# Sums over all nodes in a two-layer graph kernel: from TensorE, chunk by chunk, to running totals on VectorE

## The chip, the cores and the metric

The kernel runs on one core of one Trainium2 chip. The time is device microseconds of one execution, from three runs of the unchanged kernel. A separate execution was recorded by the hardware profiler, and all rows below come from that one. The engines are TensorE (PE, with its weight loads shown as PEld), VectorE (DVE), ScalarE (ACT), GpSimd (POOL) and SyncE (SP), which here only starts transfers.

## The reference, cut to what matters

There are 50,000 nodes with 128 features and 25,000 edges. After a layer norm come two graph layers, and after those five steps of a gated recurrent unit over the same edges. Only the two graph layers matter here. Each one does this:

```
h, _ = sort_conv(x, edge_index, blank, W, b, cw, cb, a)   # = a * x + node_out, per node
mu  = h.mean(0)                                           # over all 50,000 nodes
var = h.var(0)
h   = (h - mu) / sqrt(var + 1e-5) * g + be
x   = x + h
```

So per layer two vectors of 128 numbers are needed, the sum of h and the sum of h squared over all nodes, and nothing can be normalised before both are complete.

## The kernel before, in words

The nodes are padded to 50,176 and go in 49 chunks (NCH) of 1024 nodes. A chunk is a tile of 128 partitions by 1024 values: eight nodes (RT) of 128 features in each partition. In the last chunk only the first LASTP partitions hold real nodes.

The program is a row of stages with a barrier of all engines between some of them: the first stage (layer norm and edge tables), then a block for graph layer 0, a block for graph layer 1, and the recurrent stages. Within a block each engine runs its list of steps in program order, and semaphores order the engines among each other. A layer's block has three parts:

- `convolve`: POOL gathers messages by indirect DMA (L721) and scatters the results (L729) into o_tab in DRAM; DVE sorts, PE mixes (L860), ACT moves the result out (L784).
- `statistics`, the part that is changed. SP loads a chunk of h_tab into `hb` and of o_tab into `ob` (L887, L892, L893), four buffers of each (SR = 4). DVE computes u = a * h + o in place of `ob` (L907, signal `s_u`). ACT squares u into one of two tiles `sq` (L938, signal `s_q`). PE multiplies an all-ones matrix by u and by its square (L948), two products of 512 columns each; they accumulate over all chunks in two PSUM banks, psU and psQ, and the last product of a chunk raises `s_pe`. For the last chunk the matrix is `ones_last`, which leaves out the partitions past the last node. SP waits for `s_pe` of the chunk four earlier before it loads a new one, ACT waits for `s_pe` of the chunk two earlier before it overwrites `sq`. At the end DVE folds the banks (L912) and computes scale and shift of 128 features in some ten short steps, with one square root on ACT.
- `apply0` or `apply1`: the normalisation of all 49 chunks (L2233, L2235, L2237, then L1050 in layer 0). It has its own loads from SP.

POOL works beside this. In layer 0 it starts 196 indirect gathers of a small table into `look` (L661) as soon as the scatters of `convolve` are started: 120 (LK0) in the list of `statistics`, the other 76 in that of `apply0`, with no wait between the two lists. After 16 of the 49 chunks of `apply0` DVE runs `slots()` (L1027 to L1040), which waits until all 196 have landed and then lets POOL start 126 indirect scatters (L658). The block ends when those and the last store have landed. In layer 1 POOL has 70 such scatters beside `statistics`, and then waits for the first chunk of `apply1`.

All indirect transfers of POOL read their indices from SBUF.

Of the kernel before, what the change touches and what calls it, by code (L numbers as in the profile page):

```python
# [8 lines left out]
ALU = mybir.AluOpType  # L9
# [4 lines left out]
P = 128  # L14
# [6 lines left out]
RT = 8  # L21
NCH = NPAD // (P * RT)
LASTP = (N - (NCH - 1) * P * RT) // RT
# [13 lines left out]
SR = 4  # L37
# [41 lines left out]
def build(nc, x, src, dst, conv, gru, out):  # L79
# [4 lines left out]
    def sb(name, shape, dt=F32, c=early):  # L84
        return c.enter_context(nc.sbuf_tensor(name, shape, dt))
# [9 lines left out]
    def stage_sem(name):  # L95
        in_stage.append(nc.alloc_semaphore(name=name))
        return in_stage[-1]
# [18 lines left out]
    node_tab = dram("node_tab", (NPAD, 2), I32)  # L116
    sort_tab = dram("sort_tab", (EPAD, 2), I32)

    with ctx:
# [4 lines left out]
        iota_p = sb("iota_p", [P, 1], F32, ctx)  # L124
        iota_w = sb("iota_w", [P, HI], F32, ctx)
        identb = sb("identb", [P, P], BF16)
        ones = sb("ones", [P, P])
        ones_last = sb("ones_last", [P, P])
        later = sb("later", [P, P])
# [58 lines left out]
        with c1:  # L188
# [103 lines left out]
            def _(dve):  # L292
# [66 lines left out]
                def edge_indices():  # L359
                    dve.wait_ge(s_dst, 16 * 11)  # L360
                    st.mark(nc.vector.tensor_copy(dstf[:], edge_dst[:]))
                    for at, e in ((src_at, edge_src[:, 0:EC]), (dst_at, edge_dst[:, 1:EC + 1])):
# [35 lines left out]
                st.mark(nc.vector.tensor_scalar(row0[:], ones[:], iota_p[:, 0:1], 0.0, ALU.mult, ALU.is_equal))  # L398
                st.mark(nc.vector.tensor_scalar(ones_last[:], ones[:], iota_p[:, 0:1], float(LASTP),
                                                ALU.mult, ALU.is_lt))  # L400
                dve.wait_ge(s_src, 16 * 4)
# [39 lines left out]
            def _(pe):  # L441
# [30 lines left out]

                pe.wait_ge(s_dv, 10)
                turned(0)
# [389 lines left out]

        def statistics(layer, c, banks, table, idx, cols, j0, j1, scatter):

            n = f"st{layer}_"
            s_in = [stage_sem(f"{n}in{i}") for i in range(SR)]
            s_u = stage_sem(n + "u")
            s_q = stage_sem(n + "q")  # L870
            s_pe = stage_sem(n + "pe")
            s_dv = stage_sem(n + "dve")
# [3 lines left out]
            ob = [sb(f"{n}o{i}", [P, RT * D], F32, c) for i in range(SR)]  # L876
            sq = [sb(f"{n}q{i}", [P, RT * D], F32, c) for i in range(2)]
            tot = sb(n + "tot", [P, 2, D], F32, c)
            var = sb(n + "var", [P, D], F32, c)
# [5 lines left out]
            def sync(sp, o_ready):  # L885
                for i in range(SR):
                    sp.dma_start(hb[i][:], hv[i]).then_inc(s_in[i], 16)  # L887
                o_ready(sp)
                for i in range(NCH):
                    if i >= SR:  # L890
                        sp.wait_ge(s_pe, i - SR + 1)
                        sp.dma_start(hb[i % SR][:], hv[i]).then_inc(s_in[i % SR], 16)  # L892
                    sp.dma_start(ob[i % SR][:], ov[i]).then_inc(s_in[i % SR], 16)  # L893

# [6 lines left out]
            def vector(dve):  # L901
                st = Steps(dve, s_dv)

                for i in range(NCH):
                    k = i % SR
                    dve.wait_ge(s_in[k], 32 * (i // SR + 1))
                    nc.vector.scalar_tensor_tensor(ob[k][:], hb[k][:], ab[layer][:, 0:1], ob[k][:],  # L907
                                                   ALU.mult, ALU.add).then_inc(s_u, 1)

                dve.wait_ge(s_pe, NCH)  # L910
                for q, ps in enumerate((psU, psQ)):
# [21 lines left out]
            def scalar(act):  # L933
                for i in range(NCH):
                    act.wait_ge(s_u, i + 1)
                    if i >= 2:
                        act.wait_ge(s_pe, i - 1)
                    nc.scalar.activation(sq[i % 2][:], ob[i % SR][:], ACT.Square).then_inc(s_q, 1)  # L938
                act.wait_ge(s_dv, 6)
                nc.scalar.activation(rt[:], var[:], ACT.Sqrt, bias=epsc[:, 0:1]).then_inc(s_rt, 1)  # L940

            def tensor(pe):
                for i in range(NCH):
                    w = ones_last if i == NCH - 1 else ones
                    for t, s, ps in ((ob[i % SR], s_u, psU), (sq[i % 2], s_q, psQ)):
                        pe.wait_ge(s, i + 1)
                        for q in range(2):
                            ins = nc.tensor.matmul(ps, w[:], t[:, 512 * q:512 * (q + 1)],  # L948
                                                   start=i == 0 and q == 0, stop=i == NCH - 1 and q == 1,
                                                   skip_group_check=True)  # L950
                    ins.then_inc(s_pe, 1)
# [316 lines left out]
        with c:  # L1268
# [3 lines left out]
                0, c, banks, rk_read)  # L1272
            st_vector, st_tensor, st_scalar, st_gpsimd, st_sync, st_in = statistics(0, c, banks, node_tab, src_at, look,
                                                                                   0, LK0, False)
# [39 lines left out]
        with c:  # L1314
            banks = psum_pairs(c, "l1_ps")
            cv_vector, cv_tensor, cv_scalar, cv_gpsimd, _, _, cv_scattered, cv_free, cv_small = convolve(1, c, banks, None)
            st_vector, st_tensor, st_scalar, st_gpsimd, st_sync, st_in = statistics(1, c, banks, sort_tab, sort_at, pair,
                                                                                   SO0, EC, True)
# [949 lines left out]
```

## Time and profile before

| | us |
|---|---|
| median of three runs | 5515.18 |
| lowest, highest | 5511.57, 5521.06 |
| span of the profiled execution (the page gives no other time of it) | 6564.5 |
| statistics of layer 0 in it, from 911 to 1294 us | 383 |
| statistics of layer 1 in it, from 2132 to 2368 us | 236 |
| busy in it: PE, DVE, ACT, POOL | 4257.9, 3845.9, 2733.4, 3376.4 |

The profiled execution is 1049 us longer than the median of the runs. A row of the timeline gives start, duration, engine, line, operation, output and inputs, shape and count; the bracket is how long the engine had been idle and what ended that. "issue" means that the profile shows nothing that the engine waited for, "remote" that a signal came for which no sender stands near in the profile.

### The profile page before, as it was taken

The page shows a single profiled execution, that of the slowest core. Times are in us where ns is not written, and L with a number is a line of the kernel's source. Part 1 is how long each engine was busy: PE and PEld are TensorE (multiplying, and loading weights), DVE is VectorE, ACT ScalarE, POOL GpSimd, SP SyncE. Part 2 cuts the span into 40 slices and gives each one's busy share as a digit, 9 for nine tenths or more (in the row PEclk, how much of TensorE's full clock was granted, in tenths as well). Part 3 has the DMA queues.
Part 4 walks back from the last instruction along what each step waited for, and adds up shares of the span by engine and source line. Part 5 has one row for each costly group of instructions (what it writes and reads, how often), then busy time and mean ns, then how long its engine had stood idle before and what let it go on. Part 6 is the DMA issues. An engine that isn't in the chain of part 4 may idle for free. (4 is left out here: it accounts for less than half of the span.)

```text
span 6564.5 us, 61506 instructions
## 1 busy us (share of the span) xinstructions
PE 4257.9 (65%) x15022; PEld 2341.7 (36%) x15022; DVE 3845.9 (59%) x7518; ACT 2733.4 (42%) x5325; POOL 3376.4 (51%) x3399
## 2 busy tenths in 40 slices
PE   8944352602344754343577899789889978884586
PEld 5612121300121333232344455455445544442333
DVE  8965530397564255564466676667667756652265
ACT  6822210222222134343476654664465456433432
POOL 8766677046666434544665600640262056556666
PEclk9966676855666877677799999999999999997699
DMA  6722231694111585654476654664465456664444
GB/s 217 256 97 88 80 117 46 238 307 153 40 41 38 195 246 164 179 170 132 140 205 192 213 183 138 201 199 166 150 217 193 138 187 202 214 189 135 123 144 145
DMA packets 628093, 1062.87 MB, mean 162 GB/s; under 512 B 105048, under 2 KB 258158, under 8 KB 627740
## 3 DMA queue, kind: packets, MB, share of 16 engines
q1 hardware_dynamic: 498972, 818.46, 38.6%
q0 software_dynamic: 100544, 163.41, 9.0%
q10 hardware_dynamic: 28224, 77.08, 3.0%
q8 instruction: 126, 2.06, 0.1%
q14 instruction: 227, 1.86, 0.1%
HBM read 599.34 MB, written 464.81 MB: 162 GB/s over the span
## 5 line engine op out<-in xcount | busy, mean ns | idle before, releaser
L1864 POOL DMA_INDIRECT r_G<-msg_tab,srow x784 | 739.6, 943 | 1324.9 <-DMA msg_tab<-r_m 895.0
L860 PE MATMUL l_ps<-cv_V,cv_cwi 128*128 128x448 f32 x896 | 478.3, 702 | 916.7 <-ACT cv_ob L784 457.4
L1254 POOL DMA_INDIRECT x_tab<-a_r,node_pos x392 | 379.6, 968 | 514.7 <-DVE a_r L1211 246.7
L860 PEld LDWEIGHTS l_ps<-cv_V,cv_cwi 128*128 128x128 f32 x896 | 220.4, 253 | 1174.7 <-issue 1161.6
L2113 DVE TENSOR_TENSOR agg<-r_psS,agg 128x128 f32 x980 | 281.7, 287 | 514.7 <-DMA st_o<-o_tab 324.7
L729 POOL DMA_INDIRECT o_tab<-cv_ob,put_idx x392 | 387.7, 989 | 271.9 <-ACT cv_ob L784 147.8
L1945 PE MATMUL r_psR<-r_hin,whh 128*128 128x512 f32 x882 | 463.5, 608 | 27.3 <-ACT r_r L2066 11.4
L1896 PEld LDWEIGHTS r_psM<-wmsg,r_hnew 128*128 128x128 f32 x2744 | 355.8, 195 | 339.5 <-DVE r_hnew L2177 219.1
L1896 PE MATMUL r_psM<-wmsg,r_hnew 128*128 128x128 f32 x2744 | 384.0, 284 | 133.4 <-DVE r_hnew L2177 126.2
L721 POOL DMA_INDIRECT cv_M<-h_tab,gat_src x392 | 373.9, 954 | 119.5 <-issue 119.5
L1181 PE MATMUL l_ps<-a_bmsg,row 128*128 128x512 f32 x196 | 152.5, 871 | 429.3 <-ACT cv_M L1137 271.6
L907 DVE SCALAR_TENSOR_TENSOR st_o<-st_h,ab,st_o 128x1024 f32<-128x1024 f32 x98 | 125.9, 1285 | 507.9 <-DMA st_o<-o_tab 453.2
L784 ACT ACTIVATE cv_ob<-l_ps,cbb 128x896 f32<-128x896 f32 x56 | 56.4, 1007 | 817.5 <-remote 670.4
L948 PE MATMUL l_ps<-st_q,ones 128*128 128x512 f32 x384 | 213.0, 683 | 211.4 <-issue 181.1
L1917 PE MATMUL r_psR<-r_oin,whh 128*128 128x512 f32 x290 | 189.4, 740 | 245.5 <-issue 156.0
L658 POOL DMA_INDIRECT sort_tab<-pair,sort_at x196 | 195.6, 998 | 277.6 <-DVEq L1040 214.1
L1945 PE MATMUL r_psZ<-r_hin,whh 128*128 128x512 f32 x642 | 330.4, 596 | 11.9 <-issue 3.9
L818 DVE COPY_PREDICATED l_ps<-l_ps,cv_M 128x896 f32<-128x896 int32 x56 | 61.5, 1099 | 452.3 <-ACT cv_M L762 399.7
L2129 DVE TENSOR_TENSOR r_m<-r_psM,bmsg 128x512 f32<-128x512 f32 x343 | 235.7, 687 | 150.7 <-remote 80.3
L938 ACT ACTIVATE st_q<-st_o 128x1024 f32<-128x1024 f32 x98 | 103.3, 1056 | 514.5 <-remote 168.6
L1971 PE MATMUL r_psS<-r_sel,r_G 128*128 128x128 f32 x1960 | 293.0, 298 | 28.2 <-DMA r_G<-msg_tab,srow 17.7
L2051 ACT ACTIVATE r_dist<-iota_w,lrank 128x128 f32<-128x128 f32 x980 | 310.0, 390 | 0.0
(292 smaller groups left out, 11307.7 us busy)
## 6 DMA issues: line engine op xcount, KB each, us to landing
r_hin<-ht_tab SPq DMA_DIRECT2D x441, 256.0 KB
msg_tab<-r_m SPq DMA_DIRECT2D x392, 256.0 KB
ht_tab<-r_hnew SPq DMA_DIRECT2D x343, 256.0 KB
o_tab<-o_blank SPq DMA_DIRECT2D x98, 512.0 KB, 6.0
st_h<-h_tab SPq DMA_DIRECT2D x98, 512.0 KB
st_o<-o_tab SPq DMA_DIRECT2D x98, 512.0 KB
r_oin<-ht_tab SPq DMA_DIRECT2D x161, 256.0 KB
i_x<-x_tab SPq DMA_DIRECT2D x49, 528.0 KB
```

Source lines behind the costliest of these rows:

```text
L721: pool.indirect_dma_start(M[i % CR][:, 1 + q, :], None, h_tab[layer], bass.IndirectOffsetOnAxis(ap=gat_src[:, j:j + 1], axis=0)).then_inc( ...
L729: pool.indirect_dma_start(o_tab[layer], bass.IndirectOffsetOnAxis(ap=put_idx[:, j:j + 1], axis=0), ob[i % OR][:, q, :], None, bounds_check ...
L860: ins = nc.tensor.matmul(psO[:, h, 0:HW], cwi[m][:], V[i % 2][m][:, HW * h:HW * (h + 1)], start=m == 0, stop=m == 3)
L948: ins = nc.tensor.matmul(ps, w[:], t[:, 512 * q:512 * (q + 1)], start=i == 0 and q == 0, stop=i == NCH - 1 and q == 1, skip_group_check=True)
L1254: pool.indirect_dma_start(x2_tab, bass.IndirectOffsetOnAxis(ap=node_pos[:, j:j + 1], axis=0), rb[i % RR][:, t, :], None).then_inc(s_out[i ...
L1864: pool.indirect_dma_start(G[g % GR][:, q, :], None, msg_tab[s % 3] if s else first_tab, bass.IndirectOffsetOnAxis(ap=at, axis=0)).then_inc ...
L1896: ins = nc.tensor.matmul(psM[:, t, :], hnew[k % 2][:, P * t:P * (t + 1)], wmsg[:], start=True, stop=True)
L1945: ins = nc.tensor.matmul(ps, whh[:, g * D:(g + 1) * D], hin[k % 3][:], start=True, stop=not edges)
L1971: nc.tensor.matmul(psS[g % 2][:, q, :], G[g % GR][:, q, :], sel[g % 2][:, q, :], start=True, stop=True).then_inc(s_sel, 1)
L2051: nc.scalar.activation(dist[:, q, :], iota_w[:, 0:SW], ACT.Abs, bias=lrank[:, TQ * i + q:TQ * i + q + 1]).then_inc(s_di, 1)
L2113: nc.vector.tensor_tensor(agg[:, bass.ds(at[q], SW)], psS[g % 2][:, q, :], agg[:, bass.ds(at[q], SW)], ALU.add).then_inc(s_ev, 1)
L2129: nc.vector.tensor_tensor(mb[k % 2][:], psM[:], other, ALU.add).then_inc(s_me, 1)
```

## The change

PE no longer sees every chunk. DVE keeps two running totals in SBUF, each a tile of 128 by 1024: `sums[0]` for u and `sums[1]` for its square. They lie in two tiles of `convolve` that are free by then. DVE clears them, and in each chunk it adds u to the one and the square of the chunk before to the other. The adds of the last chunk cover only its LASTP valid partitions, so `ones_last` goes. At the end PE runs two products of 512 columns on each total. The loads of `hb` wait for `s_u`; those of `ob` for the new signal `s_au` (u added) and for `s_q`; ACT waits for `s_aq` (square added) in place of `s_pe`.

```diff
-        ones_last = sb("ones_last", [P, P])
...
+            sums = [t[:, 0:RT, :].rearrange("p t f -> p (t f)") for t in spare]
...
                     if i >= SR:
-                        sp.wait_ge(s_pe, i - SR + 1)
+                        sp.wait_ge(s_u, i - SR + 1)
                         sp.dma_start(hb[i % SR][:], hv[i]).then_inc(s_in[i % SR], 16)
+                        sp.wait_ge(s_au, i - SR + 1)
+                        sp.wait_ge(s_q, i - SR + 1)
                     sp.dma_start(ob[i % SR][:], ov[i]).then_inc(s_in[i % SR], 16)
...
+                def squares(i):
+                    m = LASTP if i == NCH - 1 else P
+                    dve.wait_ge(s_q, i + 1)
+                    if i:
+                        dve.wait_ge(s_aq, i)
+                    nc.vector.tensor_tensor(sums[1][0:m, :], sums[1][0:m, :], sq[i % 2][0:m, :], ALU.add).then_inc(s_aq, 1)
+
+                for t in sums:
+                    nc.vector.memset(t, 0.0).then_inc(s_zero, 1)
+                dve.wait_ge(s_zero, 2)
                 for i in range(NCH):
-                    k = i % SR
+                    k, m = i % SR, LASTP if i == NCH - 1 else P
                     dve.wait_ge(s_in[k], 32 * (i // SR + 1))
                     nc.vector.scalar_tensor_tensor(ob[k][:], hb[k][:], ab[layer][:, 0:1], ob[k][:],
                                                    ALU.mult, ALU.add).then_inc(s_u, 1)
+                    if i:
+                        squares(i - 1)
+                    dve.wait_ge(s_u, i + 1)
+                    if i:
+                        dve.wait_ge(s_au, i)
+                    nc.vector.tensor_tensor(sums[0][0:m, :], sums[0][0:m, :], ob[k][0:m, :], ALU.add).then_inc(s_au, 1)
+                squares(NCH - 1)
-                dve.wait_ge(s_pe, NCH)
+                dve.wait_ge(s_pe, 2)
...
                     if i >= 2:
-                        act.wait_ge(s_pe, i - 1)
+                        act.wait_ge(s_aq, i - 1)
...
-                for i in range(NCH):
-                    w = ones_last if i == NCH - 1 else ones
-                    for t, s, ps in ((ob[i % SR], s_u, psU), (sq[i % 2], s_q, psQ)):
-                        pe.wait_ge(s, i + 1)
-                        for q in range(2):
-                            ins = nc.tensor.matmul(ps, w[:], t[:, 512 * q:512 * (q + 1)],
-                                                   start=i == 0 and q == 0, stop=i == NCH - 1 and q == 1,
-                                                   skip_group_check=True)
+                for t, s, ps in ((sums[0], s_au, psU), (sums[1], s_aq, psQ)):
+                    pe.wait_ge(s, NCH)
+                    for q in range(2):
+                        ins = nc.tensor.matmul(ps, ones[:], t[:, 512 * q:512 * (q + 1)], start=q == 0, stop=q == 1,
+                                               skip_group_check=True)
                     ins.then_inc(s_pe, 1)
```

Both calls of `statistics` pass `cv_free[4:6]` as `spare`, and the step that filled `ones_last` in the first stage (L399) goes with it.

## Rows read from the trace of the kernel before

**Rows 1.** The page's first line.
```profile
span 6564.5 us, 61506 instructions
```

**Rows 2.** Busy by stretch: window, length; PE, PEld, DVE, ACT, POOL; TensorE clock, DMA, GB/s.
```profile
911.00:1294.00 383.00, 199.78 (x392) 84.14 (x392) 67.00 (x59) 53.88 (x52) 192.73 (x196) 0.75 0.41 138
1181.00:1290.00 109.00, 107.79 (x244) 47.08 (x244) 38.02 (x31) 31.80 (x31) 0.00 (x0) 0.98 0.85 308
2132.00:2368.00 236.00, 185.45 (x392) 79.71 (x392) 66.23 (x56) 52.04 (x50) 71.83 (x71) 0.87 0.64 220
3600.00:4400.00 800.00, 709.65 (x2863) 401.57 (x2861) 543.33 (x1052) 471.82 (x915) 309.81 (x329) 0.99 0.59 188
```

**Rows 3.** Timeline of layer 0's statistics near their end, and the first normalisation.
```profile
1218.64 1.88 PE L948 MATMUL l_ps<-st_q,ones 128*128 128x512 f32 x4
1222.07 1.88 PE L948 MATMUL l_ps<-st_q,ones 128*128 128x512 f32 x4
...
1280.39 1.28 DVE L907 SCALAR_TENSOR_TENSOR st_o<-st_h,ab,st_o 128x1024 f32<-128x1024 f32 x1 [2.11 <-DMA st_o<-o_tab]
...
1287.30 1.88 PE L948 MATMUL l_ps<-st_q,ones_last 128*128 128x512 f32 x4
...
1294.25 1.29 DVE L2233 SCALAR_TENSOR_TENSOR l_ps<-ap_h,ab,l_ps 128x1024 f32<-128x1024 f32 x1
```

**Rows 4.** Timeline of layer 0's statistics while POOL gathers: one chunk.
```profile
1003.32 3.78 PE L948 MATMUL l_ps<-st_q,ones 128*128 128x512 f32 x4 [16.69 <-issue]
...
1024.57 0.32 SPq L892 DMA_DIRECT2D st_h<-h_tab  x1
1024.64 1.06 ACT L938 ACTIVATE st_q<-st_o 128x1024 f32<-128x1024 f32 x1 [21.37 <-remote]
```

**Rows 5.** Waits of the whole span: waiter, released by, us in total, times, longest.
```profile
ACT cv_ob L784 <- remote: 670.4, 32, 33.9
...
ACT st_q L938 <- remote: 168.6, 9, 21.4
```

**Rows 6.** Waits of SP's queue between 960 and 1181 us.
```profile
SPq L892 <- remote: 162.2, 8, 21.6
```

**Rows 7.** Timeline of layer 0's normalisation, and POOL's scatters beside it.
```profile
1298.11 1.22 DVE L1050 TENSOR_TENSOR cv_low<-l_ps,ap_h 128x1024 f32<-128x1024 f32 x1
1299.25 1.28 DVE L2233 SCALAR_TENSOR_TENSOR l_ps<-ap_h,ab,l_ps 128x1024 f32<-128x1024 f32 x1
...
1304.24 1.28 DVE L2233 SCALAR_TENSOR_TENSOR l_ps<-ap_h,ab,l_ps 128x1024 f32<-128x1024 f32 x1
...
1379.04 1.01 POOL L658 DMA_INDIRECT sort_tab<-pair,sort_at  x1 [214.14 <-DVEq L1040]
...
1544.04 0.98 POOL L658 DMA_INDIRECT sort_tab<-pair,sort_at  x1 [0.30 <-issue]
```

**Rows 8.** Timeline of layer 0's statistics: POOL's gathers and DVE's first and last beside them.
```profile
911.11 0.99 POOL L661 DMA_INDIRECT look<-node_tab,src_at  x1 [0.31 <-issue]
...
915.76 5.25 DVE L907 SCALAR_TENSOR_TENSOR st_o<-st_h,ab,st_o 128x1024 f32<-128x1024 f32 x4 [23.56 <-DMA st_o<-o_tab]
916.18 1.69 POOL L661 DMA_INDIRECT look<-node_tab,src_at  x1 [0.30 <-issue]
...
918.17 0.98 POOL L661 DMA_INDIRECT look<-node_tab,src_at  x1 [0.30 <-issue]
...
1163.95 0.94 POOL L661 DMA_INDIRECT look<-node_tab,src_at  x1 [0.30 <-issue]
1164.15 1.28 DVE L907 SCALAR_TENSOR_TENSOR st_o<-st_h,ab,st_o 128x1024 f32<-128x1024 f32 x1 [21.28 <-issue]
```

**Rows 9.** Single lines: ns shortest/median/longest, first and last start, forms.
```profile
L721 POOL DMA_INDIRECT cv_M<-h_tab,gat_src x392: 940/944/1291, 337.3 to 2083.5; - x196
L1458 POOL DMA_INDIRECT i_found<-node_tab,sorted x196: 940/974/1702, 3155.4 to 3473.8; - x196
L1492 DVE TENSOR_TENSOR i_hnew<-i_ns,i_d x49: 691/691/693, 3168.5 to 3498.8; 128x512 f32<-128x512 f32 x49
```

More of the change, by code:

```diff
@@ L398, in _ @@
                 st.mark(nc.vector.tensor_scalar(row0[:], ones[:], iota_p[:, 0:1], 0.0, ALU.mult, ALU.is_equal))
-                st.mark(nc.vector.tensor_scalar(ones_last[:], ones[:], iota_p[:, 0:1], float(LASTP),
-                                                ALU.mult, ALU.is_lt))
                 dve.wait_ge(s_src, 16 * 4)
@@ L471, in counts @@
                                          stop=True, skip_group_check=True).then_inc(s_cnt, 1)
-                pe.wait_ge(s_dv, 10)
+                pe.wait_ge(s_dv, 9)
                 turned(0)
@@ L863, in convolve, with statistics @@
             return vector, tensor, scalar, gpsimd, sync, filled_up, scattered, low + high + M, V[0] + V[1]
-        def statistics(layer, c, banks, table, idx, cols, j0, j1, scatter):
+        def statistics(layer, c, banks, spare, table, idx, cols, j0, j1, scatter):
             n = f"st{layer}_"
@@ L870, in statistics @@
             s_q = stage_sem(n + "q")
+            s_au, s_aq = stage_sem(n + "u_added"), stage_sem(n + "q_added")
+            s_zero = stage_sem(n + "cleared")
             s_pe = stage_sem(n + "pe")
@@ L1272, in build @@
                 0, c, banks, rk_read)
-            st_vector, st_tensor, st_scalar, st_gpsimd, st_sync, st_in = statistics(0, c, banks, node_tab, src_at, look,
+            st_vector, st_tensor, st_scalar, st_gpsimd, st_sync, st_in = statistics(0, c, banks, cv_free[4:6], node_tab, src_at, look,
                                                                                    0, LK0, False)
@@ L1316, in build @@
             cv_vector, cv_tensor, cv_scalar, cv_gpsimd, _, _, cv_scattered, cv_free, cv_small = convolve(1, c, banks, None)
-            st_vector, st_tensor, st_scalar, st_gpsimd, st_sync, st_in = statistics(1, c, banks, sort_tab, sort_at, pair,
+            st_vector, st_tensor, st_scalar, st_gpsimd, st_sync, st_in = statistics(1, c, banks, cv_free[4:6], sort_tab, sort_at, pair,
                                                                                    SO0, EC, True)
```

## The prediction

> **What bounds the kernel now.** The first view is the page's head beside the runs: the profiled execution spans 6564.5 us [rows 1], the median of the runs is 5515.2 us. The profiled one is 1049 us, or 19%, longer, so before any stretch is priced one has to see which of its stretches a plain run shares.
>
> The second view is busy time by stretch [rows 2]. The statistics of layer 0 take 383 us with PE busy for 200 and POOL for 193: no engine is full. Inside lies a stretch, 1181 to 1290, in which POOL issues nothing and PE is busy for 107.8 of 109 us at a granted clock of 0.98. There the chunks are a clean 3.43 us apart (1218.64 to 1222.07 [rows 3]), DVE is busy for 38 us, and transfers keep 85% of the DMA engines busy at 308 GB/s. So the plain limit of this part is PE: 49 x 3.43 = 168 us.
>
> The third view is the timeline and the waits of the slow part [rows 4 to 6]. PE's last products of a chunk start at 1003.32 and end 3.8 us later, at 1007.1. SP and ACT, which both wait for the signal of these products, go on at 1024.6: 17.5 us after the end. SP spends 162 of 221 us so; over the whole trace ACT loses 169 us at L938 and 670 us at L784 to releases that have no sender near. Such late signals come only while POOL issues indirect transfers. Two things say that the recording makes them. First, the waits on them sum to 839 us, near the 1049 us that the plain runs don't have (not all of it on the path). Second, the rest can't give up that much: from 3600 to 4400 us PE is busy for 710 of 800 us at a clock of 0.99 [rows 2]. I therefore take it that in a plain run both statistics parts run at PE's 3.43 us per chunk, and that this is what the change competes with. The other reading is a rival below.
>
> The Trainium skill, page "NOTIFIC — the notification-queue block", section "Overflow: three behaviours, one of which stalls the engine", says that the block which writes trace records holds back its producers when its inner queues fill, and that this can throttle an engine. That would fit late signals in a recorded run alone; no row here shows the block itself.
>
> **The change, part by part.** Let S be the start of the first L907 of a statistics part.
>
> *Before, in a plain run.* PE starts at S + 1.3 and needs 168 us, some 3 us more for the first products at half clock (four take 3.78 us in place of 1.88 when PE has idled [rows 3, 4]). From PE's end, 1287.30 + 1.88 = 1289.2, to the first normalisation at 1294.25 is 5.1 us [rows 3]. So the normalisation starts at S + 177.
>
> *After: the loop.* DVE has three instructions per chunk. L907 takes 5.25 / 4 = 1.31 us in a row of four, 1.285 where POOL is idle (1.28 [rows 3]). The two adds are of a form that the trace has as L1050, 128 x 1024 with one operand in PSUM: 1.22 us, and the next instruction starts 1.14 us after its start [rows 7]. With both operands in SBUF the trace has the 512 column form alone (L1492, 691 ns [rows 9]). So the least is 1.285 + 2 x 1.14 = 3.57 us. The most is with each instruction waiting for the one before: two adds at 1.27 (the four instructions of a normalised chunk take 4.99 us, 1299.25 to 1304.24; less 1.28 and 1.14 that leaves 2.57 for two that wait [rows 7]) and 1.31, so 3.85. In the program nothing waits for the instruction just before it: the square added is that of the chunk before, and between L907 and the add of its result stands that square. I take 3.65: 48 x 3.65 = 175 us from first to last L907.
>
> *After: the end.* From the start of the last L907: 1.3 us, two adds 2.3, then PE's two products on `sums[0]`, 3.4 us at half clock since PE has idled (the four records of 1003.32 are 0.85 us apart on that reading), then the two on `sums[1]`, 3.4 us, whose add (1.2 us) is long done; then the 5.1 us. Sum 15.6 us. The normalisation starts at S + 191: **14 us later** than before, with 3.57 per chunk 10, with 3.85 24.
>
> *Loads.* SP no longer waits for PE. Its loads of a chunk go when the chunk four earlier is added, three chunks or about 11 us ahead; a load issued at 1024.57 was needed some 5 us later in the slow part, and 308 GB/s is 3.4 us for the 1.05 MB of a chunk with PE as the limit. I cost this at nothing; it is the cover of the 3.65. If transfers took longer than DVE, both kernels would be held by them (a rival). ACT's squares (1.06 us) stay hidden. The clears of the totals fall into the 23.6 us that DVE idles before its first L907 [rows 8]. L399 in the first stage is one 128-column step, below 0.4 us: nothing.
>
> *POOL, layer 0.* This is the price that the diff doesn't show. One gather is 0.94 us and 0.30 until the next, so 196 take 244 us; in the trace they took 1163.95 + 0.94 - 911.11 = 253.8 [rows 8]. The 9.8 us more fall on the 20 L907 in that time, 0.49 us each: the gather of 916.18 lasts 1.69 us, as L907 runs beside it [rows 8]. L721, beside DVE steps with an operand in PSUM, has a median of 944 and L1458, beside L1492 with two SBUF operands, one of 974 and a longest of 1702 [rows 9]. So DVE instructions that read two SBUF tiles hold up POOL, and the change makes three per chunk out of one. In a row of four only the first gather lost much, 0.75 us, the next 0.04 [rows 8]; all four together cost about 1.0 us, 0.25 each. I take that for the 147 new ones: 37 us. Bounds: 0 us, and 0.49 us per 1.285 us of DVE time over 49 x 3.73 us, 70 us.
>
> By "SBUF — State Buffer", section "Who interferes with whom", of the Trainium skill, a DVE instruction with two SBUF inputs blocks GpSimd instructions that read SBUF, yet the page infers that a tensor_tensor does not hold up the making of descriptors. By that inference this term would be 0 and the sum 5530. The row of L1458 speaks against it.
>
> What waits for POOL is `slots()`, after 16 chunks of `apply0` at 4.99 us = 80 us. Count from POOL's first gather, T (911.11), with S = T + 4.7. Before, in a plain run: DVE comes at T + 4.7 + 177 + 80 = T + 262, POOL is done at T + 244 + 49 x 0.49 + 2 for the landing = T + 270. After: DVE at T + 276, POOL at T + 244 + 37 + 2 = T + 283. From there DVE's 33 chunks and POOL's 126 scatters (1379.04 to 1545.0 in the trace [rows 7]) take alike 165 us, so a later `slots()` moves the end of the block one to one. Layer 0 loses **13 us**; with POOL's low bound and 3.57 it loses 2, with 70 us 46.
>
> *POOL, layer 1.* 70 scatters and then a wait for `apply1`: hidden even at twice their time. Layer 1 loses DVE's **14 us**.
>
> *Sum.* 13 + 14 = 27, so 5515 + 27 = 5542, rounded **5545 us**; own range 5515 + 12 = 5527 to 5515 + 46 + 24 = 5585. In the profiled execution, where the late signals go out of this loop (DVE sends and receives `s_aq`), the same steps give a gain: the first normalisation of layer 0 comes at T + 196 = 1107 in place of 1294, `slots()` at 283 in place of the 276 of DVE, so 180 us; layer 1 191 us after S in place of some 231, 40 us. Its span falls by 220, to about 6345 us. The span and the runs would then move in opposite directions.
>
> **The rivals.**
> 1. *The late signals are real in plain runs too.* Then the 220 us are won there: 5515 - 220 = **5295 us**. For it: no row is from an unrecorded run, and POOL's activity could delay PE's signals by itself. Against it: the 1049 us would need another home. It decides from the point where a plain chunk in layer 0 takes over 3.65 us. Chance 0.15.
> 2. *Transfers hold both.* If a chunk takes 3.6 us to load in a plain run, PE hid behind it and DVE does too: **5515 us**, with the end's 2 us twice 5519. For it: the DMA engines are at 85%. Against it: that is with PE as the limit, at 0.99 busy. Chance 0.15.
> 3. *POOL waits out a whole DVE instruction each time.* An add every 1.14 us is shorter than a gather's 1.24, which then just misses the gap and takes two, about 2.4 us. In 186 us 77 gathers pass, the other 119 take 148 us more: `slots()` at T + 341, layer 0 + 71, in all + 85 to 95: **5605 us**. For it: 1.69 us at 916.18. Against it: 0.98 us at 918.17. Chance 0.10.
>
> The forecast itself has 0.60. A measurement of this kernel tells about 0.2%, 11 us, from no change. Faster: rival 1 and a little of the rest, 0.18. Within 11 us: rival 2 and the low end of the forecast, 0.18. Slower: 0.64. The range reaches from 5495, somewhat below no change, to 5610, and leaves out rival 1 and the far tail of rival 3.
>
> **What would show it.** In the changed trace: the 49 L907 of each layer 3.6 to 3.9 us apart from the start with DVE over 90% busy; only eight PE products at half clock at the end; L661 at a mean of 1.1 to 1.4 us in place of 0.98; a wait of DVE in front of L1027. A span near 6345 beside slower runs would prove the recording's part. The prediction is wrong if the runs get faster by over 100 us (the late signals were real), if DVE waits for loads between chunks, or if L661 stays at 0.98 us.

## The result, and the profile after

The change makes the kernel slower: 5538.05 us median of 4 runs (5532.59 to 5543.80) beside 5513.38 of the kernel before (5508.65 to 5521.06), a ratio of 1.0044 with a 95% interval of 1.0032 to 1.0055, or some 25 us. In each of two experiments below one execution (5881.75 and 5660.18 us) came at a granted clock of 0.77 and 0.79, where the others of the same kernel have 0.87 and 0.84, and is left out.

The page of the profiled execution, its first line and the busy time of each engine; rows 1 show the first line of before:

```profile
span 5535.8 us, 60453 instructions
...
PE 3778.1 (68%) x14254; PEld 2153.7 (39%) x14254; DVE 4045.5 (73%) x7717; ACT 2750.1 (50%) x5325; POOL 3514.0 (63%) x3399
```

The span is near the runs, not 19% above them as in [rows 1]. The first recording was stretched by itself; the kernel before, recorded once more (first experiment), spans 5507.2 us, and none of the recordings made later is stretched. All comparisons below are with that second recording.

Busy time by stretch, first the statistics of layer 0, then of layer 1, in the columns of rows 2. These two answer to the first and the third of [rows 2]:

```profile
840.00:1023.00 183.00, 6.48 (x8) 2.52 (x8) 172.90 (x149) 51.79 (x49) 150.53 (x107) 0.50 0.86 288
1824.00:2002.00 178.00, 5.71 (x8) 2.23 (x8) 172.45 (x162) 53.00 (x51) 160.95 (x57) 0.52 0.90 294
```

PE has eight records of products left (four products, each shown as two records), at the half clock (0.50, the 1.2 GHz level), and DVE is busy for 94% of the first stretch and 97% of the second. DVE is now what bounds the part. Note POOL: 151 and 161 us busy with 107 and 57 instructions.

The timeline of layer 0's statistics after the change, in the middle of the loop; columns are start, duration, engine, line, operation. It answers to [rows 4] and [rows 8]:

```profile
852.99 1.21 DVE L926 TENSOR_TENSOR cv_M<-cv_M,st_o 128x1024 f32<-128x1024 f32 x1
853.06 1.96 POOL L658 DMA_INDIRECT look<-node_tab,src_at  x1 [0.30 <-issue]
854.12 1.27 DVE L919 SCALAR_TENSOR_TENSOR st_o<-st_h,ab,st_o 128x1024 f32<-128x1024 f32 x1
855.32 1.25 DVE L911 TENSOR_TENSOR cv_M<-cv_M,st_q 128x1024 f32<-128x1024 f32 x1
855.32 0.95 POOL L658 DMA_INDIRECT look<-node_tab,src_at  x1 [0.30 <-issue]
...
856.50 1.21 DVE L926 TENSOR_TENSOR cv_M<-cv_M,st_o 128x1024 f32<-128x1024 f32 x1
856.57 1.96 POOL L658 DMA_INDIRECT look<-node_tab,src_at  x1 [0.30 <-issue]
```

A chunk takes 856.50 - 852.99 = 3.51 us on DVE, and exactly two gathers pass in it. One starts 0.07 us after L926 (the add of u) has started and lasts 1.96 us: 0.94 of its own and 1.02 in which it stands until L926 is all but over and L919 about to begin. The other starts with L911 (the add of the squares) and lasts 0.95. The next chunk repeats this to the hundredth.

The end of the loop, the normalisation, and the first step of `slots()`, which answer to the last lines of [rows 3] and to [rows 7]:

```profile
1012.20 1.27 DVE L919 SCALAR_TENSOR_TENSOR st_o<-st_h,ab,st_o 128x1024 f32<-128x1024 f32 x1
...
1015.85 6.48 PE L965 MATMUL l_ps<-cv_M,ones 128*128 128x512 f32 x8 [191.15 <-DVE cv_M L926]
...
1022.37 1.29 DVE L931 TENSOR_REDUCE st_tot<-l_ps 128x128 f32<-128x512 f32 x2 [5.44 <-PE l_ps L965]
...
1027.62 1.29 DVE L2249 SCALAR_TENSOR_TENSOR l_ps<-ap_h,ab,l_ps 128x1024 f32<-128x1024 f32 x1
...
1134.58 0.94 POOL L658 DMA_INDIRECT look<-node_tab,src_at  x1 [0.30 <-issue]
1137.06 0.26 DVE L1043 CAST pf<-look 128x196 f32<-128x196 int32 x1 [29.54 <-DMA look<-node_tab,src_at]
```

DVE stands for 29.54 us in front of L1043 until POOL's last gather has landed. The same places in the kernel before, its second recording:

```profile
840.17 0.99 POOL L661 DMA_INDIRECT look<-node_tab,src_at  x1 [0.30 <-issue]
...
1022.21 1.29 DVE L2233 SCALAR_TENSOR_TENSOR l_ps<-ap_h,ab,l_ps 128x1024 f32<-128x1024 f32 x1
...
1109.52 0.94 POOL L661 DMA_INDIRECT look<-node_tab,src_at  x1 [0.30 <-issue]
1112.04 0.26 DVE L1027 CAST pf<-look 128x196 f32<-128x196 int32 x1 [9.93 <-DMA look<-node_tab,src_at]
```

Counted from T, the first gather (840.17 before, 839.95 after), and from the first step of the part, S:

| place | before, forecast | before, second recording | after, forecast | after |
|---|---|---|---|---|
| layer 0, first normalisation | S + 177 | S + 177.3 | S + 191 | S + 183.0 |
| DVE comes to `slots()` | T + 262 | T + 261.9 | T + 276 | T + 267.6 |
| `slots()` starts | T + 270 | T + 271.9 | T + 283 | T + 297.1 |
| layer 1's statistics start | | T + 956.2 | | T + 981.2 |
| layer 1, first normalisation | S + 177 | S + 178.2 | S + 191 | S + 180.4 |

The places of the kernel before came out within 2 us of the working. Of those after, DVE's came 8 to 11 us earlier than forecast and POOL's 14 later. Layer 0 loses 25 us and layer 1 two, where 13 and 14 were forecast.

### The profile page after: what moved, and what is told of

It is laid out like the page before. It is cut to its first block and busy times, and to the rows that moved or that the text cites. A ratio compares the mean times of both kernels' runs of the same rounds, so it can differ in the third digit from the quotient of the medians.

```text
span 5535.8 us, 60453 instructions
## 1 busy us (share of the span) xinstructions
PE 3778.1 (68%) x14254; PEld 2153.7 (39%) x14254; DVE 4045.5 (73%) x7717; ACT 2750.1 (50%) x5325; POOL 3514.0 (63%) x3399
## 5 line engine op out<-in xcount | busy, mean ns | idle before, releaser
L1270 POOL DMA_INDIRECT x_tab<-a_r,node_pos x392 | 379.7, 969 | 135.5 <-issue 116.7
L1912 PE MATMUL r_psM<-wmsg,r_hnew 128*128 128x128 f32 x2744 | 364.7, 276 | 3.9 <-DVE r_hnew L2193 3.9
L1987 PEld LDWEIGHTS r_psS<-r_sel,r_G 128*128 128x128 f32 x1960 | 264.5, 209 | 204.2 <-DMA r_G<-msg_tab,srow 199.3
L655 POOL DMA_INDIRECT sort_tab<-pair,sort_at x196 | 298.2, 1522 | 69.9 <-issue 62.7
L1923 PE MATMUL r_psHN<-r_hin,whh 128*128 128x512 f32 x560 | 289.9, 600 | 8.5 <-DMA r_hin<-ht_tab 8.5
L287 POOL TENSOR_SCALAR hot_hi<-iota_w,hif 128x392 bf16<-128x392 f32 x196 | 268.2, 1384 | 32.4 <-DVE occ L314 25.3
L2101 ACT ACTIVATE r_r<-r_psR,brz 128x512 f32<-128x512 f32 x245 | 168.3, 687 | 226.3 <-PE r_psR L1967 226.3
L658 POOL DMA_INDIRECT look<-node_tab,src_at x196 | 234.6, 1197 | 61.3 <-issue 61.3
```

The source lines that it names most:

```text
L655: ins = pool.indirect_dma_start(table, at, cols[:, j, :], None, bounds_check=EPAD - 1, oob_is_err=False)
L1270: pool.indirect_dma_start(x2_tab, bass.IndirectOffsetOnAxis(ap=node_pos[:, j:j + 1], axis=0), rb[i % RR][:, t, :], None).then_inc(s_out[i ...
L1912: ins = nc.tensor.matmul(psM[:, t, :], hnew[k % 2][:, P * t:P * (t + 1)], wmsg[:], start=True, stop=True)
L1923: nc.tensor.matmul(psHN[k % 2][:], whh[:, 2 * D:3 * D], hin[k % 3][:], start=True, stop=True).then_inc(s_hn, 1)
L1987: nc.tensor.matmul(psS[g % 2][:, q, :], G[g % GR][:, q, :], sel[g % 2][:, q, :], start=True, stop=True).then_inc(s_sel, 1)
```

## The experiments

Each kernel was run 4 to 12 times, in turn with the kernel before, unless said otherwise. Of the code only a few changed lines are shown. The kernel before gave 5513.84, 5513.61, 5519.61 and 5515.10 us in the four groups of runs, so ratios are what is compared.

**The kernel before, recorded again** (no edit, one run).

> The kernel before, unchanged, recorded once more. Theory: the 839 us of late PE signals belonged to that one recording and not to the kernel; then the span is close to the plain 5513 us, chunks of layer 0's statistics stand 3.43 us apart also while POOL gathers, and the gathers end some 270 us after they start, about 8 us after DVE comes for them. Rival: a recording of this kernel always stretches PE's signals, since PE sums every chunk; then the span is near 6560 us again, with chunks 22 us apart, while the plain time stays at 5513.

Measured: 5508.99 us, span 5507.2. The late signals are gone (the waits of ACT at L784 and L938 on releases without a sender, 839 us in the first recording, are absent), PE's chunks are 3.43 us apart while POOL gathers, so the 1049 us belonged to one recording, and the first rival (they are real) falls.

**The change in one layer alone.** The changed `statistics` is called for layer 0, or for layer 1, and the one of before for the other.

> Layer 0 has the running totals on DVE, layer 1 the sums on PE as before. Theory: what costs is POOL's gathers, held up by DVE in layer 0 alone, and slots() that waits for them; of the 25 us layer 0 has about 21: 5534 us. Rival: the loss is DVE's longer loop and the end of the part, the same in each layer: half of it, 5526 us.

> Layer 1 has the running totals on DVE, layer 0 the sums on PE as before. Theory: no one waits for POOL in layer 1, so only the loop (3.47 in place of 3.43 us per chunk) and the end count: about 3 us, 5517 us. Rival (loop and end alike in both layers): 5526 us.

Measured: layer 0 alone 5534.73 us, ratio 1.0041 (1.0027 to 1.0054); layer 1 alone 5517.48, ratio 1.0009 (1.0000 to 1.0018). Both are as the theory says. The loss is layer 0's, the layer in which POOL's gathers are waited for.

**Totals in PSUM.** The two running totals stand in PSUM banks and ACT copies them out at the end, so that of DVE's three steps only the first still reads two SBUF tiles.

```
-nc.vector.tensor_tensor(sums[1][0:m, :], sums[1][0:m, :], sq[i % 2][0:m, :], ALU.add)
+nc.vector.tensor_tensor(run[1][0:m, :], run[1][0:m, :], sq[i % 2][0:m, :], ALU.add)
...
```

> The changed kernel with the two running totals in PSUM: the two adds of a chunk then have one SBUF operand each. At the end ACT copies each total to SBUF for PE, about 1 us more per layer. Same number and size of DVE instructions. Theory: two SBUF operands hold up POOL; then the gathers take about 1.05 us again in place of 1.20, end about 270 us after they start, and the time is 5513 + 4 to + 8 = 5517 to 5521 us. Rival: POOL is held up by DVE being busy at all, or the loss is the loop: 5538 us, as the changed kernel, or 2 us more.

Measured: 5537.39 us, ratio 1.0044 (1.0030 to 1.0057): nothing gained, the time that the rival named. The theory with a price per instruction fails here: two of the three steps with two SBUF operands are gone, and the gathers still take 1.179 us on average (1.197 with all three). The timeline of this kernel, two chunks of layer 0:

```profile
899.85 1.29 DVE L921 SCALAR_TENSOR_TENSOR st_o<-st_h,ab,st_o 128x1024 f32<-128x1024 f32 x1
900.06 1.90 POOL L658 DMA_INDIRECT look<-node_tab,src_at  x1 [0.30 <-issue]
...
902.26 0.94 POOL L658 DMA_INDIRECT look<-node_tab,src_at  x1 [0.30 <-issue]
903.31 1.29 DVE L921 SCALAR_TENSOR_TENSOR st_o<-st_h,ab,st_o 128x1024 f32<-128x1024 f32 x1
903.51 1.91 POOL L658 DMA_INDIRECT look<-node_tab,src_at  x1 [0.30 <-issue]
```

The one step left catches one gather in every chunk, 0.20 us after its start. In the kernel before, where the same step catches a gather only now and then, the lengths tell the rule (second recording):

```profile
861.74 1.28 DVE L907 SCALAR_TENSOR_TENSOR st_o<-st_h,ab,st_o 128x1024 f32<-128x1024 f32 x1 [3.09 <-DMA st_o<-o_tab]
862.28 1.56 POOL L661 DMA_INDIRECT look<-node_tab,src_at  x1 [0.30 <-issue]
...
865.04 1.28 DVE L907 SCALAR_TENSOR_TENSOR st_o<-st_h,ab,st_o 128x1024 f32<-128x1024 f32 x1 [2.01 <-DMA st_o<-o_tab]
865.40 1.74 POOL L661 DMA_INDIRECT look<-node_tab,src_at  x1 [0.30 <-issue]
...
867.87 1.28 DVE L907 SCALAR_TENSOR_TENSOR st_o<-st_h,ab,st_o 128x1024 f32<-128x1024 f32 x1 [1.55 <-DMA st_o<-o_tab]
868.70 1.28 POOL L661 DMA_INDIRECT look<-node_tab,src_at  x1 [0.30 <-issue]
```

Start of the gather after the start of L907, and its length: 0.54 and 1.56, 0.36 and 1.74, 0.83 and 1.28. The sum is 2.10 or 2.11 each time, and so it is for every gather of this recording that starts 0.10 to 1.14 us behind L907: less its own 0.94, the gather is let in 1.16 us after the step's start, 0.12 ahead of the step's recorded end. "To the step's end" stands for that below. From this a second theory, which the next runs test: the price is not one per instruction. A caught gather ends 2.11 us after the step's start; the second one behind it would start at 2.11 + 0.30 + 0.94 + 0.30 = 3.65. On an even beat of 3.46 us that is 0.19 inside the next step, as the trace has it, so one gather is caught in every chunk for good, and two pass per chunk instead of 2.8.

**No step with two SBUF operands.** ACT also scales h into a PSUM bank, and DVE's first step becomes an add with one operand in PSUM; once on the kernel with the totals in PSUM, once on the kernel before.

```
-nc.vector.scalar_tensor_tensor(ob[k][:], hb[k][:], ab[layer][:, 0:1], ob[k][:], ALU.mult, ALU.add)
...
+nc.scalar.activation(hp[i % 2][:], hb[i % SR][:], ACT.Copy, scale=ab[layer][:, 0:1])
+nc.vector.tensor_tensor(ob[k][:], hp[i % 2][:], ob[k][:], ALU.add)
```

> The kernel with its totals in PSUM, and ACT also scales each h tile into a PSUM bank, so that DVE's first step of a chunk becomes a plain add with one operand in PSUM: no DVE instruction of the part reads two SBUF tiles any more, though DVE is as busy as after the change. Theory (an instruction with two SBUF operands holds POOL's gather to its end, and the loop's even beat keeps the two in step): the gathers fall back to a mean near 0.95 us and 1.24 us apart, the last one lands near T + 246 (T is the first gather), DVE comes to slots() at T + 266 and waits for nothing. Of the change's 25 us in layer 0 the 29 us of waiting go and DVE's few stay: about 5511 to 5518 us. Rival (a busy DVE holds POOL, whatever its operands): gathers stay near 1.18 us, 5537 us.

> The kernel before with only that edit: ACT scales h into PSUM, DVE adds o to it; the sums stay on TensorE. Theory: the 84 gathers that lie beside the fused step lose their 0.3 us each, the last gather lands near T + 246 in place of T + 270, and slots() starts when DVE is there, T + 262: 10 us less, 5504 us. If the extra pass through ACT makes DVE later, it gives a part of that back. Rival (POOL's gathers are slow for another reason than the operands): 5513 us, mean gather 1.06.

Measured: 5506.26 us, ratio 0.9981 (0.9973 to 0.9990), and 5502.85, ratio 0.9981 (0.9972 to 0.9990). The gathers of all three kernels, from the groups by line (busy us, mean ns): totals in PSUM; that with h through PSUM; the kernel before with h through PSUM:

```profile
L658 POOL DMA_INDIRECT look<-node_tab,src_at x196 | 231.1, 1179 | 62.7 <-issue 62.7
```
```profile
L658 POOL DMA_INDIRECT look<-node_tab,src_at x196 | 185.0, 944 | 64.0 <-issue 64.0
```
```profile
L661 POOL DMA_INDIRECT look<-node_tab,src_at x196 | 185.1, 944 | 61.9 <-issue 61.9
```

Busy time in the loop of the first of the two (columns of rows 2), and the first step of its `slots()`:

```profile
850.00:1005.00 155.00, 0.00 (x0) 0.00 (x0) 155.00 (x138) 94.62 (x92) 113.89 (x122) 0.50 0.90 310
```
```profile
1104.09 0.25 DVE L1059 CAST pf<-look 128x196 f32<-128x196 int32 x1
```

DVE is busy for all of the 155 us, as after the change, yet no gather is held. `slots()` starts when DVE is there, without a wait. So it is the operands, not DVE's load, and the hold cost the kernel before some 10 us too. The first of the two came out 5 us below its forecast, as its loop takes 3.39 us per chunk in place of 3.46.

**A slower loop on purpose.** The totals in PSUM again; in layer 0 each of the two adds is made in three pieces.

```
+cut = (0, 344, 688, 1024) if layer == 0 else (0, 1024)
+parts = list(zip(cut, cut[1:]))
...
-nc.vector.tensor_tensor(run[1][0:m, :], run[1][0:m, :], sq[i % 2][0:m, :], ALU.add)
+for a, b in parts:
+    nc.vector.tensor_tensor(run[1][0:m, a:b], run[1][0:m, a:b], sq[i % 2][0:m, a:b], ALU.add)
```

> The kernel with its totals in PSUM, and in layer 0 each of the two adds is made in three pieces: the same work, four more instructions per chunk, so DVE's loop of layer 0 gets slower on purpose, from 3.46 to about 3.74 us per chunk. Theory (a gather that starts inside the one step with two SBUF operands is held to that step's end): a held gather ends 2.11 us after that step's start, the second after it would start at 2.11 + 1.24 + 0.30 = 3.65. With a chunk of 3.46 that is 0.19 inside the next step, so one gather per chunk is held for good; with 3.74 it falls ahead of the step, three gathers pass per chunk and hardly one is held. The last gather lands near T + 250 in place of 293, DVE reaches the slots some 13 us later, at T + 280, without a wait: layer 0 gains 15 us though its loop is slower, about 5522 us. Rival (each DVE instruction costs POOL something, or DVE's time counts): POOL no earlier, 5537 to 5552 us.

Measured: 5524.35 us, ratio 1.0009 (1.0000 to 1.0018), where the faster loop had 1.0044 (1.0030 to 1.0057): 0.35%, or 19 us, won by a loop that is 0.3 us per chunk slower. Its timeline:

```profile
900.67 1.31 DVE L925 SCALAR_TENSOR_TENSOR st_o<-st_h,ab,st_o 128x1024 f32<-128x1024 f32 x1
900.73 0.94 POOL L658 DMA_INDIRECT look<-node_tab,src_at  x1 [0.30 <-issue]
901.90 1.35 DVE L917 TENSOR_TENSOR l_ps<-l_ps,st_q 128x344 f32<-128x344 f32 x3
901.97 0.94 POOL L658 DMA_INDIRECT look<-node_tab,src_at  x1 [0.30 <-issue]
...
903.22 0.94 POOL L658 DMA_INDIRECT look<-node_tab,src_at  x1 [0.30 <-issue]
904.43 1.29 DVE L925 SCALAR_TENSOR_TENSOR st_o<-st_h,ab,st_o 128x1024 f32<-128x1024 f32 x1
904.47 0.95 POOL L658 DMA_INDIRECT look<-node_tab,src_at  x1 [0.30 <-issue]
```

With a beat of 3.75 us three gathers pass per chunk, and of all 196 only three are held: the one beside L925, which the theory had ahead of that step, mostly starts 0.04 to 0.06 us behind it and gets through. The gathers end at T + 250.3 in place of 293.5, and `slots()` starts at T + 278 in place of 295.

**`slots()` later, and fewer scatters in layer 0**, on the changed kernel; the second line is changed in the second of two kernels only.

```
-if i == NCH // 3:
+if i == 22:
...
-SO0 = 126
+SO0 = 100
```

> The kernel after with slots() placed behind 22 normalised chunks of layer 0 in place of 16, so DVE no longer stands still for POOL there. Theory (POOL's own chain, 196 gathers and then 126 scatters, sets the end of the layer): the wait of 29 us in front of the slots goes, but POOL now gets its slots no earlier than before, so the layer ends where it did: 5538 us, or a few more. Rival (DVE's wait is the loss): DVE gains 29 us, 5509 us.

> The same with 26 of the 126 scatters moved from layer 0 to layer 1 (SO0 100 in place of 126), where they stand in front of a wait. Theory: POOL's chain in layer 0 is 26 x 1.29 = 34 us shorter and DVE's chain sets the end, near T + 437: about 5512 us if layer 1 hides the 26. Rival (DVE's loss is what counts and POOL's does not): no less than with slots() moved alone.

Measured: 5542.47 us, ratio 1.0048 (1.0035 to 1.0061), and 5542.60, ratio 1.0049 (1.0036 to 1.0062). The first is as the theory says: DVE's wait goes (3.3 us of 29.5 left) and nothing is won, since POOL's chain sets the end of the layer: its last scatter ends at T + 469.0, in the changed kernel at T + 468.0. The second is a miss. Layer 1 does start 27 us earlier, at T + 954.2 in place of 981.2, but the 27 us are given back there. POOL's timeline in layer 1, first the changed kernel, then the one with 26 scatters moved:

```profile
2010.45 0.98 POOL L655 DMA_INDIRECT sort_tab<-pair,sort_at  x1 [0.30 <-issue]
2011.74 0.97 POOL L1270 DMA_INDIRECT x_tab<-a_r,node_pos  x1 [0.31 <-issue]
```
```profile
2017.94 0.98 POOL L655 DMA_INDIRECT sort_tab<-pair,sort_at  x1 [0.30 <-issue]
2019.23 0.97 POOL L1270 DMA_INDIRECT x_tab<-a_r,node_pos  x1 [0.30 <-issue]
```

Behind its share of `sort_tab`, POOL has 392 scatters of L1270 to issue for `apply1`, one per 1.32 us (516 us in the changed kernel), and these end the layer. They start at T + 1178.3 in place of 1171.8, 6.5 us later in place of 27 earlier. The reason is again the hold: beside the loop a scatter of layer 1 takes 3.16 us, one per chunk of 3.47 (46 of the 70), as this piece of the changed kernel shows:

```profile
1901.12 1.22 DVE L911 TENSOR_TENSOR cv_M<-cv_M,st_q 128x1024 f32<-128x1024 f32 x1
1901.17 3.16 POOL L655 DMA_INDIRECT sort_tab<-pair,sort_at  x1 [0.30 <-issue]
...
1902.26 1.22 DVE L926 TENSOR_TENSOR cv_M<-cv_M,st_o 128x1024 f32<-128x1024 f32 x1
1903.39 1.28 DVE L919 SCALAR_TENSOR_TENSOR st_o<-st_h,ab,st_o 128x1024 f32<-128x1024 f32 x1
...
1904.63 3.17 POOL L655 DMA_INDIRECT sort_tab<-pair,sort_at  x1 [0.30 <-issue]
```

This scatter stands through two steps, L911 and L926, and is let in as L919 begins. In layer 1 the number of steps with two SBUF operands does count: the 70 scatters take 2.49 us on average with three such steps, 1.38 with one (totals in PSUM) and 0.98 with none.

**The sums shared out.** TensorE sums the squares chunk by chunk as before, with two products in place of four; DVE adds the u chunks up in a PSUM total. A second kernel also takes h through PSUM.

```
-for t, s, ps in ((ob[i % SR], s_u, psU), (sq[i % 2], s_q, psQ)):
+pe.wait_ge(s_q, i + 1)
...
+nc.vector.tensor_tensor(run[0:m, :], run[0:m, :], ob[i % SR][0:m, :], ALU.add)
```

> The sums shared out: TensorE sums the squares chunk by chunk as before (two products per chunk), DVE adds the u chunks up in a PSUM total, which ACT copies out at the end. PE needs some 1.7 us and DVE 2.4 us per chunk, so what is left is the loads: 1.05 MB per chunk, 3.1 us if the DMA engines go from 0.90 busy to full. Theory: layer 1's loop gets 0.3 x 48 = 15 us shorter less 2 at the end; layer 0's gathers still wait beside the fused step, so its slots come near T + 270 as before and little is won there: about 5497 us. Rival (transfers hold the loop at 3.4 us): 5513 us.

> The same with ACT scaling h into PSUM, so that no DVE step reads two SBUF tiles. Theory: gathers at 0.944 us, done at T + 247; both layers start to normalise some 13 us earlier than in the kernel before, layer 0's slots at about T + 253: 2 x 13 us below the kernel before with that edit alone, about 5478 us. Rival (transfers hold the loop at 3.4 us): 5504 us.

Measured: 5463.68 us, ratio 0.9893 (0.9877 to 0.9910), and 5469.87, ratio 0.9903 (0.9887 to 0.9918). Both beat both kernels, the first by 33 us more than forecast, the second by 8; the 19 us that the second was to be ahead of the first are not there. Its loop takes 2.71 us per chunk, in place of the 3.1 reckoned from the DMA engines' share. Busy time by stretch inside layer 0's loop, first the kernel before, then this one:

```profile
850.00:1008.00 158.00, 158.00 (x368) 69.85 (x368) 57.39 (x45) 48.58 (x46) 122.48 (x108) 1.00 0.86 301
```
```profile
850.00:975.00 125.00, 92.39 (x187) 31.89 (x185) 110.45 (x92) 48.05 (x46) 97.26 (x92) 0.99 1.02 380
```

Before, PE is busy for all of 158 us; with the sums shared no engine is, the loads run at 380 GB/s in place of 301, and DVE waits some 0.3 us per chunk for them. The DMA engines now read as full (1.02), so as far as these rows show it is the loads that hold this loop now. At 2.71 us the rule gives a caught gather 3.65 - 2.71 = 0.94 inside the fused step and a hold of only 0.22; the trace has most at 0.93 to 0.98 and 1.16 us long. Taking the hold away altogether frees POOL by 9 us more (T + 249.6 in place of 258.8), but that kernel's loop is less even, 132 and 142 us from first to last in the two layers in place of 130 and 123, and by their intervals the two can't be told apart.

**The shared sums, with POOL's work spread anew**: `slots()` behind 23 chunks, 26 scatters moved to layer 1.

> The shared sums (squares on TensorE, u on DVE), with slots() behind 23 normalised chunks in place of 16 and 26 scatters moved from layer 0 to layer 1. Theory: DVE stands still for 34 us in front of the slots, as POOL's gathers land at T + 259 and DVE is there at T + 225. Normalised chunk 23 comes at T + 146 + 23 x 4.99 = T + 261, so that wait goes; POOL's 100 scatters then end near T + 264 + 100 x 1.29 = T + 393, beside DVE's last chunk near T + 396 in place of 424: 28 us less. Layer 1's 96 scatters need some 120 us and the loop and its end 136: still hidden. So 5464 - 28 = 5436 us. Rival (what was won in layer 0 is given back in layer 1, as with slots() moved in the changed kernel): 5464 us.

Measured: 5435.42 us, ratio 0.9854 (0.9837 to 0.9870), 80 us less than before and the fastest of all. That is the forecast. Layer 1's 96 scatters end 129 us after its first step and its normalisation begins at 140, so here nothing is given back.

## Why the prediction was right, and where it was not

The time came out at 5538 where 5545 was named, and by the mechanism that was named: PE's limit gives way to a DVE limit a little above it, and POOL's gathers, held beside DVE, bring `slots()` late. But the two parts of the sum, 13 us for layer 0 and 14 for layer 1, were each off by 12 us (25 and 2), in opposite directions, and cancelled: that the total came so near is luck.

- **The stretched recording.** That plain runs have PE's 3.4 us per chunk was right, and the start of `slots()` at T + 270 with it (271.9). That every recording is stretched was wrong: the span was forecast near 6345 and is 5535.8. Beside the second recording of the kernel before (5507.2) it rose by 28.6 us, as the runs did, and not in the opposite direction. What stretched that one recording was not found; that the block writing the trace records did it, no run here shows.
- **The loop.** 3.65 us per chunk was too much: 3.51 in layer 0, 3.47 in layer 1, below the least I gave, 3.57. I took L907 at its duration, 1.285; in the loop the next step starts 1.20 after it. In layer 0 the step behind L911, beside which the gather that is not held runs, starts 1.18 us after it in place of the 1.135 of layer 1: that makes the chunk there 0.05 longer. The first chunk has no square to add besides. So 167.6 us from first to last in place of 175, and in layer 1 165.4, against 164.0 of the kernel before: that is why layer 1 lost 2 us and not 14.
- **The end.** From the last L919 (1012.20) to the normalisation (1027.62) are 15.4 us; 15.6 was forecast, with PE's products at half clock.
- **POOL's price.** This is the step that failed. I charged 0.25 us to each of 147 instructions that I called new, 37 us in layer 0. But 147 is all three steps of a chunk; 49 of them are the old L907, to which I had charged 0.49 each in the kernel before. With 0.49 kept for these and 0.25 for the 98 adds the sum would have been 48.5 us and `slots()` at T + 295, near the measured 297, though by a rule that does not hold. All gathers together took 234.6 us in place of the 185.0 that they need unheld: 49.6 us held, 22.9 in the kernel before. The price of the gathers is one hold per chunk, chunk time less two gathers, 3.51 - 2 x 1.24 = 1.03, and nearly the same with three steps that read two SBUF tiles as with one (3.46 - 2 x 1.24 = 0.98). With three it hangs on hundredths: the second gather starts within 0.01 us of L911's start and is not held. In a row of four L907 the timeline had shown one gather held and the next not [rows 8], and the held one ends 2.11 us behind the first L907's start, the same sum as later; averaging over the four hid the rule.
- **Layer 1's scatters** were called hidden even at twice their time. Beside the loop they took three times theirs, 3.16 us, and were hidden with nothing to spare: the last ends at 2011.43 and L1270 follows at 2011.74, 10.1 us behind the first normalisation, where it is 9.6 with the totals in PSUM and POOL long free. The run with 26 more shows where that ends.
- **The rivals.** Late signals in plain runs: out. Transfers holding both kernels: out, since the loop with shared sums loads a chunk in 2.71 us; a DMA share of 0.85 or 0.90 was no limit. POOL waiting out a whole DVE instruction each time: right in kind. Its price, every gather caught and about 2.4 us from one to the next, was too high for layer 0, where one of two is caught, and too low for layer 1's scatters beside the loop, where every one is, and for two steps: 3.47 us from one to the next.
- **The signals named.** DVE over 90% busy, eight records of products at half clock, gathers at 1.1 to 1.4 us (1.197), a wait in front of `slots()`: all there. DVE waited for no load in the loop (busy for 160.00 of 160 us from 850 to 1010). The spacing of 3.6 to 3.9 us and the span were not.

The prediction weighed the inference on the page "SBUF — State Buffer" of the Trainium skill, section "Who interferes with whom", that a tensor_tensor does not hold up the making of descriptors. In the changed kernel the gather of 853.06 stands 1.02 us, until L926, a tensor_tensor with both inputs in SBUF, is all but over. The measurement decides against the inference; the page's rule ahead of it, that an instruction with at most one SBUF input, outside the 2-port modes, does not contend, agrees with the mean of 944 ns of the gathers in the two kernels with h through PSUM. The sum of 5530 that the prediction gave for the inference does not follow from its terms: a price of 0 leaves `slots()` to DVE, T + 276 against T + 270, and with layer 1's 14 us that is 5535.

Open are two things: why a scatter in layer 1 is not let in between L911 and L926, while it is between L926 and L919, and what stretched the first recording.

## What to carry to other kernels

Before work moves to VectorE, look at what GpSimd issues beside it: a DVE step that reads two SBUF tiles held an indirect DMA's issue to the step's end here, so work out where in the loop's beat each issue starts and how many fit into one beat. A price per step misses this: three such steps cost layer 0's gathers hardly more than one (1.20 and 1.18 us each), and layer 1's scatters far more (2.49 and 1.38). If one operand of each such step can stand in PSUM the hold is gone, and even a slower beat can be better. Where one engine bounds a loop, share its work out (half the sums on TensorE, half on VectorE) rather than move all of it to the next engine, which will bound it again.

## What was not expected of the hardware

- A loop made 0.3 us per chunk slower freed GpSimd's chain by 43 us (T + 250.3 in place of 293.5) and the kernel by 19.
- In the kernel before, a gather that starts up to 0.06 us behind L907 is not held (0.94 us long); one that starts 0.10 us behind it is, to the step's end (2.00 us). In layer 1 of the changed kernel, though, scatters that start 0.05 us behind L911 are held.
- The loads of this part reach 380 GB/s with the sums shared, though at 300 GB/s the DMA engines already read as 0.86 to 0.90 busy. At 380 they read as 1.02: 26% more bytes than at 301 for 19% more share, so the share understated what was left.
- One recording can be 19% longer than the runs and the other recording of the same kernel.
